# Merging the opening with the projection stage, and letting GpSimd fill the constant ends of the bands

### What is the reference?

```python
qkv = q @ in_proj_weight.T + in_proj_bias
qh = qh / math.sqrt(d)
scores = jnp.einsum('bhid,bhjd->bhij', qh, kh)
rel = jnp.clip(pos[None, :] - pos[:, None], -K, K) + K
bias_r = jnp.einsum('bhid,rd->bhir', qh, rel_pe)
bias = jnp.take_along_axis(bias_r, jnp.broadcast_to(rel[None, None], (b, h, l, l)), axis=-1)
attn = jax.nn.softmax(scores + bias, axis=-1)
out = jnp.einsum('bhij,bhjd->bhid', attn, vh)
...
x = _layernorm(x + attention(x))
bw = mean(abs(w), axis=1) * sign(w)          # for w1 and w2
h = gelu(x @ bw1.T + b1)
x = _layernorm(x + h @ bw2.T + b2)
```

### What was edited?

The opening's block is dissolved. The projection stage's block now begins with the four transposes of the projection weights; the ends of the position table are spread over the partitions by a small matmul instead of sixteen transfers; the signs, mean magnitudes and transposes of the other weights come after the eight batches, their sources placed in buffers that are otherwise used later or are free by then. In the attention stage ScalarE copies 130 columns of a band tile in one instruction, and GpSimd repeats the constant end over the other 126 in SBUF, for both tiles of a chunk but without the last tile of a step; the first ten chunks are still filled by ScalarE. In GpSimd's program the fill of a chunk stands ahead of its waiting band reads, and the row maxima ahead of the second of these reads.

```diff
-            with ExitStack() as c0:
...
-                block = c0.enter_context(nc.Block())
-
-                @block.sync
-                def _(sp):
-                    sp.dma_start(w_in_s[:], w_in.rearrange("(j p) e -> p j e", p=P)).then_inc(s_win, 16)
-                    sp.dma_start(w1_s[:], w1.rearrange("(j p) e -> p j e", p=P)).then_inc(s_w1, 16)
-                    sp.dma_start(w2_s[:], w2.rearrange("(j p) e -> p j e", p=P)).then_inc(s_w, 16)
-                    sp.dma_start(w_out_s[:], w_out.rearrange("(j p) e -> p j e", p=P)).then_inc(s_w, 16)
-
...
-                    for n in range(0, 4, 2):
-
-                        src, dst = jobs[n]
-                        act.wait_ge(s_tr, n + 1)
-                        nc.scalar.activation(dst[:, 0:E], bank[n % 8][:, 0:E], ACT.Copy, scale=float(D) ** -0.5)
-                        nc.scalar.activation(dst[:, E:2 * E], bank[n % 8][:, E:2 * E], ACT.Copy).then_inc(s_eva, 1)
-                    act.wait_ge(s_w1, 16)
-                    nc.scalar.activation(sgn1[:], w1_s[:], ACT.Sign).then_inc(s_sgn, 1)
-                    act.wait_ge(s_w, 32)
-                    nc.scalar.activation(sgn2[:], w2_s[:], ACT.Sign).then_inc(s_sgn, 1)
-                    act.wait_ge(s_dve, 2)
-                    nc.scalar.activation(rel_parts[:, 0, :], rel_d[:], ACT.Copy).then_inc(s_rel, 1)
-                    for n in range(4, len(jobs), 2):
-                        evacuate(n)
-
-                @block.gpsimd
-                def _(pool):
...
+            w1_s = carried[:, 0:KH * E].rearrange("p (j e) -> p j e", j=KH)
+            w2_s = carried[:, KH * E:2 * KH * E].rearrange("p (j e) -> p j e", j=2)
+            sgn1 = x_s[:, 0]
+            sgn2 = x_s[:, 1].rearrange("p n e -> p (n e)").rearrange("p (j e) -> p j e", j=2)
...
+            rel_two = sb("rel_two", [D, 2], F32)
+            repeat = sb("repeat", [D, P], F32)
+            rel_ends = sb("rel_ends", [P, 2], F32)
...
+            FIRST_SIGN, LAST_JOB = 5, len(jobs) - 1
...
+                sp.dma_start(w_in_s[:], w_in.rearrange("(j p) e -> p j e", p=P)).then_inc(s_win, 16)
+                sp.dma_start(relT[:], rel.rearrange("r d -> d r"), allow_slow_non_contiguous=True).then_inc(s_relT, 16)
+                sp.wait_ge(s_set, 3)
                 for a in range(SLOTS * HG):
                     sp.dma_start(flat(band_scr, a * NT * P * BAND_ROW,
                                       [[BAND_ROW, P], [P * BAND_ROW, NT], [1, P]]),
                                  zeros[:]).then_inc(s_zero, 16)
                 sp.dma_start(band_scr[SLOTS * HG * NT * P:, 0:P], zeros[0:1, 0]).then_inc(s_zero, 16)
+                sp.dma_start(w_out_s[:], w_out.rearrange("(j p) e -> p j e", p=P)).then_inc(s_w, 16)
+                sp.dma_start(w1_s, w1.rearrange("(j p) e -> p j e", p=P)).then_inc(s_w, 16)
+                sp.dma_start(w2_s, w2.rearrange("(j p) e -> p j e", p=P)).then_inc(s_w, 16)
+                sp.wait_ge(s_rel, 2)
+                for h in range(HG):
+                    for t in range(TERMS):
+                        row = h * ROW_TILE + t * D
+                        sp.dma_start(rel_terms[row:row + D, :].bitcast(F32),
...
+                act.dma_start(rel_two[:], flat(rel, 0, [[1, D], [(R - 1) * D, 2]]),
+                              allow_slow_non_contiguous=True).then_inc(s_two, 16)
+                act.dma_start(b_col[:], b_in[0:2 * E].rearrange("(j p) -> p j", p=P),
+                              allow_slow_non_contiguous=True).then_inc(s_bias, 16)
+                act.dma_start(bv_row[:], flat(b_in, 2 * E, [[0, P], [1, E]])).then_inc(s_bv, 16)
+                for n in range(0, 4, 2):
+
+                    src, dst = jobs[n]
+                    act.wait_ge(s_tr, n + 1)
+                    nc.scalar.activation(dst[:, 0:E], bank[n % 8][:, 0:E], ACT.Copy, scale=float(D) ** -0.5)
+                    nc.scalar.activation(dst[:, E:2 * E], bank[n % 8][:, E:2 * E], ACT.Copy).then_inc(s_eva, 1)
+                act.wait_ge(s_dve, 3)
+                nc.scalar.activation(rel_parts[:, 0, :], rel_d[:], ACT.Copy).then_inc(s_rel, 1)
+                act.dma_start(b1_col[:], b1.rearrange("(j p) -> p j", p=P),
+                              allow_slow_non_contiguous=True).then_inc(s_rows, 16)
+                act.dma_start(bo_row[:], flat(b_out, 0, [[0, P], [1, E]])).then_inc(s_rows, 16)
+                act.dma_start(b2_row[:], flat(b2, 0, [[0, P], [1, E]])).then_inc(s_rows, 16)
...
+                act.wait_ge(s_w, 16 * 3)
+                act.wait_ge(s_turned, 4 * B)
+                nc.scalar.activation(sgn1, w1_s, ACT.Sign).then_inc(s_sgn, 1)
+                nc.scalar.activation(sgn2, w2_s, ACT.Sign).then_inc(s_sgn, 1)
+                for n in range(4, len(jobs), 2):
+                    evacuate(n)
+
...
+                pool.dma_start(x_s[:, 0], x[0].rearrange("(j p) e -> p j e", p=P)).then_inc(s_x[0], 16)
+                nc.gpsimd.memset(ident[:], 0.0).then_inc(s_set, 1)
+                pool.wait_ge(s_set, 1)
+                nc.gpsimd.affine_select(out=ident[:], in_=ident[:], compare_op=ALU.not_equal, fill=1.0,
+                                        base=0, pattern=[[-1, P]], channel_multiplier=1).then_inc(s_set, 1)
+                pool.dma_start(x_s[:, 1], x[1].rearrange("(j p) e -> p j e", p=P)).then_inc(s_x[1], 16)
+                nc.gpsimd.memset(zeros[:], 0.0).then_inc(s_set, 1)
+                nc.gpsimd.memset(eps_col[:], EPS).then_inc(s_set, 1)
+                nc.gpsimd.memset(token[:, 0:1], 0.0).then_inc(s_lo, 8)
+                nc.gpsimd.memset(token[:, 1:2], 0.0).then_inc(s_vev, 4)
+                nc.gpsimd.memset(v_s[:, 0, :, :, :, D:VC], 1.0).then_inc(s_store[0], 16 * STORES)
+                nc.gpsimd.memset(v_s[:, 1, :, :, :, D:VC], 1.0).then_inc(s_store[1], 16 * STORES)
...
+                dve.wait_ge(s_set, 2)
+                nc.vector.tensor_copy(repeat[:].rearrange("p (h d) -> p h d", d=D),
+                                      over(ident[0:D, 0:D], P // D, 1)).then_inc(s_repeat, 1)
+                dve.wait_ge(s_spread, 1)
+                nc.vector.tensor_copy(rel_ends[:], bank[4][:, 0:2]).then_inc(s_dve, 1)
+                for n in range(1, 4, 2):
+                    evacuate(n)
+                dve.wait_ge(s_bias, 16)
+                dve.wait_ge(s_dve, 1)
+                nc.vector.tensor_scalar(bq_col[:], b_col[:, 0:2], float(D) ** -0.5, None, ALU.mult)
+                nc.vector.tensor_scalar(bk_left[:], b_col[:, 2:4], rel_ends[:, 0:1], None, ALU.add)
+                nc.vector.tensor_scalar(bk_right[:], b_col[:, 2:4], rel_ends[:, 1:2], None,
+                                        ALU.add).then_inc(s_dve, 1)
+                dve.wait_ge(s_relT, 16)
+                nc.vector.tensor_scalar(rel_d[:, 0:P], relT[:, 0:P], relT[:, 0:1], None, ALU.subtract)
+                nc.vector.tensor_scalar(rel_d[:, P:2 * P], over(relT[:, R - 1], P, 1), relT[:, 0:1], None,
+                                        ALU.subtract)
+                nc.vector.tensor_scalar(rel_d[:, 2 * P:3 * P], relT[:, 0:P], relT[:, R - 1:R], None,
+                                        ALU.subtract).then_inc(s_dve, 1)
+                dve.wait_ge(s_rel, 1)
+                nc.vector.tensor_tensor(rel_parts[:, 1, :], rel_d[:], rel_parts[:, 0, :].bitcast(F32),
+                                        ALU.subtract).then_inc(s_rel, 1)
+                dve.wait_ge(s_bv, 16)
                 with dve.Fori(0, B // 2) as i:
...
+                evacuate(FIRST_SIGN)
+                dve.wait_ge(s_sgn, 2)
+                for j in range(2):
+                    nc.vector.tensor_tensor_reduce(out=w2_s[:, j, :], in0=w2_s[:, j, :], in1=sgn2[:, j, :],
+                                                   scale=1.0 / HID, scalar=0.0, op0=ALU.mult, op1=ALU.add,
+                                                   accum_out=alpha2[:, j:j + 1]).then_inc(s_dve, 1)
+                dve.wait_ge(s_dve, 5)
+                for j in range(2):
+                    nc.vector.tensor_copy(alpha2_wide[:, j, :], over(alpha2[:, j], P, 1)).then_inc(s_src, 1)
+                for n in range(FIRST_SIGN + 2, len(jobs), 2):
+                    evacuate(n)
+                for j in range(KH):
+                    nc.vector.tensor_tensor_reduce(out=w1_s[:, j, :], in0=w1_s[:, j, :], in1=sgn1[:, j, :],
+                                                   scale=1.0 / E, scalar=0.0, op0=ALU.mult, op1=ALU.add,
+                                                   accum_out=alpha1[:, j:j + 1])
...
+                pe.wait_ge(s_set, 2)
+                pe.wait_ge(s_two, 16)
+                pe.wait_ge(s_repeat, 1)
+                nc.tensor.matmul(bank[4][:, 0:2], repeat[:], rel_two[:],
+                                 start=True, stop=True).then_inc(s_spread, 1)
+                pe.wait_ge(s_win, 16)
+                for n in range(4):
+                    turn_weights(n)
+                pe.wait_ge(s_eva, 2)
+                pe.wait_ge(s_evd, 2)
```

(147 more changed lines are left out.)

250 lines of the change are left out of this document (44 added, 206 removed).

### What did one profiled run look like?

One profiled execution on the slowest core, in us unless ns is written; L12 is line 12 of the kernel. 1 busy time (PEld: TensorE's weight loads), 2 busy tenths in 40 slices (PEclk: granted clock), 3 DMA queues, 4 the chain that ended last, 5 costly groups with the idle time before them and its releaser, 6 DMA issues. The chain is left out here.

```text
span 2407.3 us, 47366 instructions
## 1 busy us (share of the span) xinstructions
PE 2228.7 (93%) x14578; PEld 1261.6 (52%) x14578; DVE 1739.9 (72%) x3444; ACT 1690.6 (70%) x2623; POOL 927.0 (39%) x1373
## 2 busy tenths in 40 slices
PE   4998599999999999999999999999999999799997
PEld 3565244444444444444444444444444443688886
DVE  3454477777777777777777777777777773588885
ACT  2443267777777777777777777777777776466676
POOL 0000443343344334443344433444344432466663
PEclk9999589999999999999999999999999999899999
DMA  6998777677777777777777777777777772433321
GB/s 182 370 334 316 212 200 206 197 210 208 202 209 203 209 208 206 205 210 207 204 205 204 215 206 203 210 202 208 210 201 208 203 204 78 105 100 109 106 66 45
DMA packets 335035, 468.56 MB, mean 195 GB/s; under 512 B 90261, under 2 KB 263014, under 8 KB 334950
## 3 DMA queue, kind: packets, MB, share of 16 engines
q0 software_dynamic: 120960, 215.78, 35.3%
q1 hardware_dynamic: 200950, 243.05, 30.8%
q10 hardware_dynamic: 13040, 8.80, 1.2%
HBM read 244.73 MB, written 221.25 MB: 194 GB/s over the span
## 5 line engine op out<-in xcount | busy, mean ns | idle before, releaser
L907 ACT ACTIVATE probs<-weigh_ps 128x1024 f32<-128x1024 f32 x1024 | 1049.6, 1025 | 373.0 <-PE weigh_ps L1074 370.2
L959 DVE CUSTOM_DVE_ANT_1 ring_ps<-ring_ps,band_all 128x512 f32<-128x512 f32 x1008 | 680.8, 715 | 263.2 <-PE ring_ps L1035 262.9
L1035 PE MATMUL ring_ps<-keys,queries 48*128 48x512 f32 x2048 | 825.0, 467 | 35.4 <-DVE partial_max L948 9.8
L1074 PE MATMUL weigh_ps<-queries,keys 50*128 50x512 f32 (+3 forms) x2688 | 751.5, 386 | 1.4 <-ACT probs L907 0.6
L948 DVE TENSOR_REDUCE partial_max<-ring_ps 128x2 f32<-128x1024 f32 x512 | 627.7, 1226 | 144.3 <-PE ring_ps L1035 101.3
L1035 PEld LDWEIGHTS ring_ps<-keys,queries 48*128 48x128 f32 x2048 | 370.7, 187 | 520.1 <-issue 408.5
L1091 PE MATMUL sum_ps<-probs,values 128*32 128x512 f32 x4096 | 547.4, 606 | 0.1
L1059 PE MATMUL weigh_ps<-ident,band_all 128*128 128x128 f32 x2048 | 363.6, 290 | 36.4 <-ACT carried L895 33.2
L1074 PEld LDWEIGHTS weigh_ps<-queries,keys 50*128 50x128 f32 x2688 | 356.4, 186 | 14.9 <-ACT probs L907 9.5
L791 POOL DMA_DIRECT2D band_all<-band_scr x320 | 226.6, 713 | 348.6 <-DMA band_scr<-carried 337.1
L1059 PEld LDWEIGHTS weigh_ps<-ident,band_all 128*128 128x128 f32 x2048 | 214.0, 141 | 267.4 <-ACT probs L907 104.6
(11 more groups left out here) (117 smaller groups left out, 1897.6 us busy)
## 6 DMA issues: line engine op xcount, KB each, us to landing
band_scr<-carried SPq DMA_DIRECT2D x256, 512.0 KB, 4.4
band_all<-band_scr POOLq DMA_DIRECT2D x128, 512.0 KB, 7.5
band_all<-band_scr POOLq DMA_DIRECT2D x128, 256.0 KB, 3.2
keys<-k_scr POOLq DMA_DIRECT2D x128, 240.0 KB, 9.0
k_scr<-k_parts SPq DMA_DIRECT2D x16, 1792.0 KB, 8.3
q_scr<-q_parts SPq DMA_DIRECT2D x16, 1024.0 KB, 6.4
queries<-q_scr POOLq DMA_DIRECT2D x128, 128.0 KB, 3.0
o_scr<-weighted_s SPq DMA_DIRECT2D x64, 256.0 KB, 9.0
```

The lines of the kernel that those rows point to most:

```text
L907: nc.scalar.activation(probs[:, u % PROBS], weigh_ps[weigh_of["scores", at]][:], ACT.Exp).then_inc(s_pr, 1)
L959: nc.vector.tensor_tensor_reduce(out=both, in0=both, in1=bias, scale=1.0, scalar=LOWEST, op0=ALU.add, op1=ALU.max, accum_out=partial_max[: ...
L1035: nc.tensor.matmul(dst, query_rows(c, h, ROWS, tile * P, (tile + 1) * P), key_rows(c, h, ROWS, c0, c0 + 512), start=True, stop=True, tile_ ...
L1074: last = nc.tensor.matmul(weigh_ps[weigh_of["scores", at]][:, h, e0 * P:e1 * P], key_rows(c, h, QROWS, k0, k0 + P), query_rows(c, h, QROWS ...
```

### How long did it take before?

| what | value |
|---|---|
| time, median of 3 (lowest, highest) | 2412.16 us (2412.0, 2413.09) |
| the profiled execution: time, span | 2409.02 us, 2407.3 us |
| busy in the span: PE, DVE, ACT, POOL | 93%, 72%, 70%, 39% |
| first transpose of x; first work of the attention stage | 42.5 us; 244.5 us |
| TensorE's granted clock, 340 to 1960 us | 0.99 to 1.00 |
| ScalarE's exponential (L907), x1024 | 1025 ns each |
| ScalarE's two copies of a band tile (L893, L895), x448 each | 378 ns, 392 ns |

### What happened to the run time?

Faster: a run takes 1.8% less time than it did.

The changed kernel takes 2367.55 us (2367.33 to 2368.25, four runs) beside 2412.08 us for the kernel before on the same chip: a ratio of 0.982, 95% interval 0.9807 to 0.9834, 44.5 us less.

The account below looks back on a forecast made before the run. The prediction took TensorE to pace projection, and its wait for ScalarE's second copy to cost time in attention. Taking 25 us for the opening and 28 for attention from 2412 gave 2359 us, 2338 to 2388 in 8 of 10 cases.

Parts of the forecast that it names:

- ScalarE's first copy of xT at about 12 us: Opening: with only projection weights and two small tables in front, ScalarE's first xT copy comes 30 us earlier.
- the prediction had set aside a microsecond: Opening and projection: a microsecond or so allowed for crowded transfers within the 25 us saved.
- The rest of the projection stage moves along: Projection stage: TensorE sets its pace, about 24 us a batch, so the rest moves with the earlier start.
- The moved sign and scale work costs 4 us at the end: End of projection: after two hidden signs, VectorE has about 8 us more work, so the stage ends 4 us later.
- a shorter copy at each tile lets TensorE's wait nearly vanish, 28 us: Attention: one 130-column copy replaces two of 0.38 us; TensorE's 31.0 us idle should nearly go; stage gain 28 us.
- The 92.7 us at the weight loads: Attention: TensorE's wait at its weight load in 1560 us, quoted beside 31.0 us of visible idle.
- part of the gain would move into ScalarE's own waits for products: Attention: ScalarE, not saturated, takes part of the gain as waits for products; no separate size given.
- The rival: the fills slow VectorE, or hold back the negated maxima: Attention: either effect costs 1.5 us in each of 31 steps, no copy gain, 2434 us; chance of slower 0.04.
- in the change itself the maxima find GpSimd free: Attention: GpSimd, given about a microsecond per tile pair, has passed the fill ahead when the row maxima arrive.

### Why was the prediction right about the total, and where its steps missed?

The forecast was 53 us less, 25 from the opening and 28 from attention, and the kernel became 44.5 us faster. By the traces the opening gave 21.5 us (the attention stage starts at 223.03 instead of 244.53 us) and the attention stage 20.4 us (63 steps in 1684.7 instead of 1705.1 us). The direction and the two sources were right; by the traces both terms were too large, and the picture behind the second one was wrong. By the times of the runs the split is less even: the opening alone gave a ratio of 0.9931 (0.9915 to 0.9948), which is 17 us, and the rest of the change 27 us. In that kernel's profile 4 us of the earlier start were lost again in the first steps, where TensorE sat idle for 3.63 us because GpSimd's waiting band read stood ahead of the row maxima there, as in the kernel before; its 63 steps were 22.1 us longer than those of the changed kernel.

**The opening: ScalarE's first copy of xT at about 12 us.** The forecast put this copy 30 us earlier. It came at 18.08 us, 25.6 us earlier than the 43.65 us of before. The step priced only what TensorE needs. ScalarE's program also had, ahead of the batches, the high part of the table of relative positions, whose 8 KB transfer in single elements landed 13.3 us after its issue, and then three issues of transfers that ended only at 17.9 us. With that work given to VectorE and the issues put first, the copy came at 12.54 us, the attention stage at 218.76 us, and the time was 0.9786 of the kernel before (0.9761 to 0.9811) instead of 0.982 (0.9807 to 0.9834). So 5.5 of the 6.1 us by which the copy came later than 12 us stood in this queue. The table itself landed no earlier in that run, 13.5 us after its issue; whether the large transfers beside it, for which the prediction had set aside a microsecond, make it so late was not tested.

**The rest of the projection stage moves along.** Nearly: the last query store was issued 24.6 us earlier, 1.0 us less than the first copy. The first four products of the first batch were 0.85 us apart instead of 0.43; the granted clock was 0.50 of full speed in 20 to 24 us, after TensorE had been idle for 7.11 us.

**The moved sign and scale work costs 4 us at the end.** From the last query store to the attention stage it was 7.4 us before and 10.5 us after, so 3.1 us; VectorE's sums, which the forecast had as the last work there, end at 222.8 us and the stage starts at 223.03. The three pieces give the 21.5 us: 25.6 less 1.0 less 3.1.

**Attention: a shorter copy at each tile lets TensorE's wait nearly vanish, 28 us.** Only half the visible wait went, 31.0 to 15.2 us, and the gain is 20.4 us, of which the shorter wait makes 17 (0.27 us in each of 63 steps); a single wait of 2.1 us for the negated maxima, which the kernel before had in this stretch, is most of the rest. The step that failed is "one copy replaces two, so that wait should nearly go": the prediction put the wait down to ScalarE's second copy alone. They were 57 waits of 0.53 us, one in each step of 27 us, at the one tile of eight where ScalarE copies the weighted sums ahead of the band. There the change takes one of ScalarE's instructions (0.26 us from start to start) out of the queue in front of TensorE, and the copy of the sums keeps its place, which leaves a wait of 0.26 us; everywhere else TensorE's stream of matmuls covers the band copy. With GpSimd's fill for this tile alone the 63 steps took 1685.4 us, beside 1684.7 with all fills. With the band copied before the weighted sums, the merged opening and no fill at all, they took 1664.5 us, twice the gain; with that swap and the fills 1664.7 us. That is the main cause of the gain in attention: one entry less in ScalarE's queue ahead of one wait per step, and not ScalarE's lower load. The 92.7 us at the weight loads, which the prediction also quoted, were mostly hidden: with the fill of one tile they were 88.0 us in 1500 us, with all fills 46.0, and TensorE's matmul stream sat idle behind the band copy for 15.0 and 14.9 us. That part of the gain would move into ScalarE's own waits for products was right, and it was most of it: they grew from 309.4 to 401.1 us in 400 to 1900 us, while its work fell from 1175.8 to 1084.3 us.

The Trainium skill, Perfetto Trace Analysis, section "Tensor Engine Instruction (MATMUL, LD_WEIGHTS)", says that ScalarE, VectorE and GpSimd take their instructions strictly in order. The trace agrees: in the kernel before, ScalarE's two copies of the band start at 1025.32 us, behind its copy of the weighted sums (1024.82, 0.60 us), and TensorE waits for the second of them until 1026.02 us. The Trainium skill, Perfetto Trace Analysis, section "Optimizing Scalar/DVE Operations", speaks of ScalarE or VectorE causing bubbles on other engines without being saturated; here ScalarE was busy 78% of 400 to 1900 us before and did so once in 27 us.

**The rival: the fills slow VectorE, or hold back the negated maxima.** The first half did not happen. VectorE's two main instructions in 400 to 1900 us, before and after:

```profile
L959 DVE CUSTOM_DVE_ANT_1 ring_ps<-ring_ps,band_all 128x512 f32<-128x512 f32 x867 | 585.1, 716 | 227.4 <-PE ring_ps L1035 227.1
L948 DVE TENSOR_REDUCE partial_max<-ring_ps 128x2 f32<-128x1024 f32 x440 | 539.5, 1226 | 95.9 <-PE ring_ps L1035 85.5 <-issue 0.4
```

```profile
L977 DVE CUSTOM_DVE_ANT_1 ring_ps<-ring_ps,band_all 128x512 f32<-128x512 f32 x878 | 592.7, 716 | 230.6 <-PE ring_ps L1053 230.3
L966 DVE TENSOR_REDUCE partial_max<-ring_ps 128x2 f32<-128x1024 f32 x446 | 546.9, 1226 | 77.3 <-PE ring_ps L1053 67.3 <-issue 0.8
```

716 and 1226 ns in both, with 390 fills of 395 ns beside them. The Trainium skill, SBUF — State Buffer, section "Who interferes with whom", says that a VectorE instruction with at most one input in SBUF, outside the two-port modes, does not contend with GpSimd; here the first of the two has one input in SBUF and one in PSUM and the second reads PSUM alone, and the trace agrees. The second half is real, and the change holds it off by its own reordering: with the waiting band read put back ahead of the row maxima, beside the fills, TensorE sat idle 28.8 us for the negated maxima in 400 to 1900 us, the kernel took 2392.07 us, and none of the attention gain was left (1708.9 us for the 63 steps). The prediction was right that in the change itself the maxima find GpSimd free: GpSimd waited for them 57 times in 400 to 1920 us, and TensorE for the negated maxima once, for 0.4 us. Its price for the other case, 1.5 us in each of 31 steps, had both numbers off: there are 64 steps, and the 28.8 us were 32 waits of 0.9 us.

### What carries over to other kernels?

Look at when the engine that sets the pace sits idle, not at the sum of its waits: one wait at the same place in every step names the queue to reorder, and here swapping ScalarE's copy of the band with its copy of the sums gave 42 us where taking 118 us of work off ScalarE gave 20. A wait of weight loads need not cost anything: here 88.0 us of it and 46.0 us of it went with the same idle time of the matmuls. Before work is moved to an engine whose program also waits for transfers, check what stands behind those waits; and when a stage is moved forward, every engine's program in front of it has to be free, not just that of the busiest one.

### What did the runs show of the hardware?

A granted clock of 1.00 does not always go with full speed in the records. In the changed kernel the first four products of the first batch were 0.85 us apart, with a granted clock of 0.50 in 20 to 24 us. With the table's work and three issues taken out of ScalarE's program ahead of the batches they were also 0.85 us apart (from 15.95 us on), with a recorded 1.00 in 15 to 19 us; later ones were 0.43 us apart. Why was not tested.

A short stall of TensorE at the start of the attention stage can cost more than its own length. In the changed kernel the clock is 1.00 from 300 us on. In the kernel with the opening alone TensorE sat idle for 3.63 us up to 305.98 us, and the clock was 0.50 in 306 to 310 us after 1.00 in 296 to 304. With the change and the band copied before the weighted sums it sat idle for 1.71 us up to 301.54 us, and the clock was 0.50 in 302 to 310 us. These two kernels took 100.5 and 100.3 us from the start of the stage to the first copy of the weighted sums, and the other six 94.8 to 97.2 us. Among these is one with a stall of 1.34 us up to 303.64 us, after which the clock stayed at 1.00. No run holds everything else fixed, so the share of the stall and that of the clock are not told apart.
